# Patch embedding with weights and bias centred over channels, the bias as a one-row product, and loads in order of need

## The edit

The weights lose their mean over channels once, ahead of the first group, and so does the bias, so that the product comes out centred. The bias enters as a product of a row of ones (`unit`, one partition) with the centred bias, which opens the accumulation in PSUM. ScalarE squares out of PSUM; VectorE multiplies by the gain out of PSUM, and scales afterwards. GpSimd raises group n+1 to the power ahead of its wait for group n, and keeps only the addition of the offset. The loops are written out. VectorE starts with the first two images, `pew`, `ident`, `cols` and `rows`; the other two images and the remaining constants are loaded behind these. The memset of the pixels' padding is gone.

```diff
@@ -291,111 +279,145 @@
             px = part.enter_context(nc.sbuf_tensor("px", [TP, PAIRS, 4, 4 * (HW + GW)], F32))
             patches = part.enter_context(nc.sbuf_tensor("patches", [TP, GW, 16], F32))
             patchT = part.enter_context(nc.sbuf_tensor("patchT", [128, 2, TP], F32))
-            gained = part.enter_context(nc.sbuf_tensor("gained", [TP, GW, C], F32))
-            pew = part.enter_context(nc.sbuf_tensor("pew", [128, GW * C], F32))
+            pew = part.enter_context(nc.sbuf_tensor("pew", [128, GW, C], F32))
+            pemean = part.enter_context(nc.sbuf_tensor("pemean", [128, GW], F32))
+            bmean = part.enter_context(nc.sbuf_tensor("bmean", [1, 1], F32))
+            bias = part.enter_context(nc.sbuf_tensor("pebias", [1, GW, C], F32))
+            unit = part.enter_context(nc.sbuf_tensor("unit", [1, TP], F32))
+            moment = part.enter_context(nc.sbuf_tensor("moment", [TP, 2, 2, GW], F32))
+            G = PAIRS * GROUPS
+
+            def embed_group(n):
+
+                return group(n % 2, GW * (n // 2))
+
             with nc.Block() as block:
                 @block.sync
                 def _(e):
-                    for p in range(PAIRS):
+                    def load_images(p, signal):
                         for b in range(2):
                             e.dma_start(px[HW * b:HW * (b + 1), p, :, 0:4 * HW],
-                                             img[2 * p + b, 0].rearrange("(h i) w -> h i w", i=4)).then_inc(on["image_loaded"].sem, 16)
-                    e.dma_start(pew[:], d["pew"]).then_inc(on["image_loaded"].sem, 16)
-                    for to, src in loads:
+                                        img[2 * p + b, 0].rearrange("(h i) w -> h i w", i=4)).then_inc(signal.sem, 16)
+
+                    load_images(0, on["image_loaded"])
+                    e.dma_start(pew[:].rearrange("k w c -> k (w c)"), d["pew"]).then_inc(on["embedding_loaded"].sem, 16)
+                    for to, src in loads[0:3]:
+                        e.dma_start(to, src).then_inc(on["embedding_loaded"].sem, 16)
+                    load_images(1, on["late_image_loaded"])
+                    for to, src in loads[3:]:
                         e.dma_start(to, src).then_inc(on["constants_loaded"].sem, 16)
+                    e.wait_ge(on["constants_loaded"].sem, on["constants_loaded"].at(16 * (len(loads) - 3)))
 
                 @block.gpsimd
                 def _(e):
-                    e.memset(neghalf[:], -0.5).then_inc(on["cleared"].sem, 1)
-                    e.memset(px[:, :, :, 4 * HW:], 0.0).then_inc(on["cleared"].sem, 1)
-                    e.memset(sq[:, :, 0:1], EPS ** 2).then_inc(on["cleared"].sem, 1)
-                    e.memset(sq[:, :, C + 1:], EPS).then_inc(on["cleared"].sem, 1)
-                    e.memset(xr[:, PAIRS * HW:, :], 0.0).then_inc(on["cleared"].sem, 1)
+                    for i, (a, v) in enumerate(((neghalf[:], -0.5), (unit[:], 1.0), (sq[:, :, 0:1], EPS ** 2), (sq[:, :, C + 1:], EPS),
+                                                (xr[:, PAIRS * HW:, :], 0.0))):
+                        e.memset(a, v).then_inc(on["cleared"].sem, 1)
                     e.wait_ge(on["cleared"].sem, on["cleared"].at(5))
 
-                    def body(n, p, w, p1, w1):
-                        norm_gpsimd(e, n)
+                    def inverse_deviation(n):
+                        e.wait_ge(on["squares_summed"].sem, on["squares_summed"].at(n + 1))
+                        e.tensor_tensor(moment[:, n % 2, 1], moment[:, n % 2, 0], neghalf[:], ALU.pow).then_inc(on["rstd_ready"].sem, 1)
+
+                    inverse_deviation(0)
+                    for n in range(G):
+                        if n + 1 < G:
+                            inverse_deviation(n + 1)
                         e.wait_ge(on["normalised"].sem, on["normalised"].at(n + 1))
-                        e.tensor_tensor(gained[:], normed[:, p], row("peg"), ALU.mult).then_inc(on["gain_applied"].sem, 1)
-                        e.wait_ge(on["gain_applied"].sem, on["gain_applied"].at(n + 1))
-                        e.tensor_tensor(group(p, w), gained[:], row("pen"), ALU.add).then_inc(on["embedded"].sem, 1)
-                        e.wait_ge(on["embedded"].sem, on["embedded"].at(n + 1))
-                    loop_groups(e, body)
+                        e.tensor_tensor(embed_group(n), normed[:, n % 2], row("pen"), ALU.add).then_inc(on["embedded"].sem, 1)
+                    e.wait_ge(on["embedded"].sem, on["embedded"].at(G))
 
                 @block.vector
                 def _(e):
-                    e.wait_ge(on["image_loaded"].sem, on["image_loaded"].at(16 * 5))
-                    e.wait_ge(on["constants_loaded"].sem, on["constants_loaded"].at(16 * len(loads)))
-                    e.wait_ge(on["cleared"].sem, on["cleared"].at(5))
+                    def take_patches(n):
+                        if n < 2:
+                            loaded = on["late_image_loaded" if n else "image_loaded"]
+                            e.wait_ge(loaded.sem, loaded.at(32))
+                        e.wait_ge(on["patches_transposed"].sem, on["patches_transposed"].at(n))
+                        w = GW * (n // 2)
+                        e.tensor_copy(patches[:].rearrange("q w (i j) -> q w i j", i=4),
+                                      px[:, n % 2, :, 4 * w:4 * (w + GW)].rearrange("q i (w j) -> q w i j", j=4)).then_inc(on["patches_ready"].sem, 1)
+
+                    def apply_gain(n):
+                        e.wait_ge(on["squared"].sem, on["squared"].at(n + 1))
+                        e.wait_ge(on["normalised"].sem, on["normalised"].at(max(n - 1, 0)))
+                        e.tensor_tensor(cent[:, n % 2], bank[4 + n % 2][0:TP, :].rearrange("q (w c) -> q w c", c=C), row("peg"), ALU.mult
+                                        ).then_inc(on["gain_applied"].sem, 1)
+
+                    def scale(n):
+                        e.wait_ge(on["gain_applied"].sem, on["gain_applied"].at(n + 1))
+                        e.wait_ge(on["rstd_ready"].sem, on["rstd_ready"].at(n + 1))
+                        e.wait_ge(on["embedded"].sem, on["embedded"].at(max(n - 1, 0)))
+                        e.tensor_tensor(normed[:, n % 2], cent[:, n % 2], per_token(moment[:, n % 2, 1]), ALU.mult
+                                        ).then_inc(on["normalised"].sem, 1)
+
+                    step = on["weights_centred"]
+                    e.wait_ge(on["embedding_loaded"].sem, on["embedding_loaded"].at(16 * 4))
+                    take_patches(0)
+                    e.tensor_reduce(out=pemean[:], in_=pew[:], axis=AX, op=ALU.add).then_inc(step.sem, 1)
+                    e.tensor_reduce(out=bmean[:], in_=rows[0:1, ROWS.index("peb")], axis=AX, op=ALU.add).then_inc(step.sem, 1)
+                    e.wait_ge(step.sem, step.at(1))
+                    e.scalar_tensor_tensor(pew[:], pemean[:].unsqueeze(2).broadcast_to([128, GW, C]), -1.0 / C, pew[:], ALU.mult, ALU.add
+                                           ).then_inc(step.sem, 1)
+                    e.wait_ge(step.sem, step.at(2))
+                    e.scalar_tensor_tensor(bias[:], bmean[:].unsqueeze(2).broadcast_to([1, GW, C]), -1.0 / C,
+                                           rows[0:1, ROWS.index("peb")].unsqueeze(1).broadcast_to([1, GW, C]), ALU.mult, ALU.add
+                                           ).then_inc(step.sem, 1)
+                    take_patches(1)
+                    for n in range(G):
+                        e.wait_ge(on["squared"].sem, on["squared"].at(n + 1))
+                        e.tensor_reduce(out=moment[:, n % 2, 0], in_=sq[:, :, 1:C + 2], axis=AX, op=ALU.add).then_inc(on["squares_summed"].sem, 1)
+                        apply_gain(n)
+                        if n + 2 < G:
+                            take_patches(n + 2)
+                        if n:
+                            scale(n - 1)
+                    scale(G - 1)
                     for l in range(BLOCKS):
                         e.tensor_scalar(qbias[:, l:l + 1], col(f"qb{l}"), SCALE, None, ALU.mult).then_inc(on["qbias_ready"].sem, 1)
-
-                    def take_patches(n, p, w):
-
-                        e.wait_ge(on["patches_transposed"].sem, on["patches_transposed"].at(n))
-                        e.nop(nofuse=True)
-                        e.tensor_copy(patches[:].rearrange("q w (i j) -> q w i j", i=4),
-                                           px[:, p, :, bass.ds(4 * w, 4 * GW)].rearrange("q i (w j) -> q w i j", j=4)).then_inc(on["patches_ready"].sem, 1)
-
-                    def take(n, p, w):
-                        e.wait_ge(on["convolved"].sem, on["convolved"].at(n + 1))
-                        e.tensor_tensor(group(p, w), bank[4 + p][0:TP, :].rearrange("q (w c) -> q w c", c=C),
-                                             row("peb"), ALU.add).then_inc(on["conv_biased"].sem, 1)
```

(84 more changed lines are left out.)

## The computation

```python
def _layernorm(x, g, b):
    m = x.mean(-1, keepdims=True)
    v = ((x - m) ** 2).mean(-1, keepdims=True)
    return (x - m) * jax.lax.rsqrt(v + 1e-05) * g + b
h = jax.lax.conv_general_dilated(x, pe_w, (4, 4), 'VALID', dimension_numbers=('NCHW', 'OIHW', 'NCHW'))
h = h + pe_b[None, :, None, None]
t = h.reshape(B, C, H * W).transpose(0, 2, 1)
t = _layernorm(t, pe_ng, pe_nb)
for i, shift in enumerate((0, SHIFT)):
    ...
    t = _swin_block(t, p, shift, rpi, amask)
```

## The kernel as it stood

| what | before |
|---|---|
| median of three runs | 2407.26 us |
| the profiled execution | 2413.52 us, span 2411.7 us |
| share of the span: TensorE, VectorE, ScalarE, GpSimd | 84%, 71%, 58%, 54% |
| first 512-channel product of the embedding starts | 19.75 us |
| start of the next block | 106.4 us |
| from 30 to 60 us busy: TensorE, VectorE, ScalarE, GpSimd | 13.03, 21.32, 4.67, 23.37 us |
| granted clock of TensorE in that stretch | 1.00 |
| one VectorE sum, centring or scaling of a group (L220, L222, L227, L233) | 0.69 to 0.74 us |
| ScalarE's squares of a group (L242) | 0.63 us |
| mean of a 112x112 transpose from 112 rows to 128: L382, in the embedding; L1216, in the full attention | 444 ns; 274 ns |

### One profiled run, no edit

The page is one execution under the profiler, slowest core; times in us unless marked ns, Lnnn a source line. Parts: engine busy times, 40 slices in busy tenths (PEclk is TensorE's granted clock), DMA queues, the critical chain, the costliest instruction groups (busy, mean ns, idle before and its releaser), DMA issues. The chain is left out here.

```text
span 2411.7 us, 43972 instructions
## 1 busy us (share of the span) xinstructions
PE 2020.0 (84%) x15732; PEld 971.5 (40%) x15732; DVE 1703.2 (71%) x3403; ACT 1399.3 (58%) x2323; POOL 1312.6 (54%) x678
## 2 busy tenths in 40 slices
PE   3249999987489996796699899989989997899997
PEld 0034555533345553343333343334334333444443
DVE  4568999965779997776656666666666664677874
ACT  1146676755456764466466566666666655565664
POOL 4746666623466665423455555555545655365655
PEclk9999999989589997897699899999999998899999
DMA  1000000000000000000200000000000000000000
GB/s 26 4 0 2 0 0 0 0 4 5 0 2 0 0 0 0 5 1 14 54 1 1 1 1 1 1 1 1 1 1 1 1 1 14 1 13 9 13 9 16
DMA packets 8629, 12.07 MB, mean 5 GB/s; under 512 B 4071, under 2 KB 6172, under 8 KB 8252
## 3 DMA queue, kind: packets, MB, share of 16 engines
q1 hardware_dynamic: 8508, 10.48, 1.7%
HBM read 4.05 MB, written 3.21 MB: 3 GB/s over the span
## 5 line engine op out<-in xcount | busy, mean ns | idle before, releaser
L1319 POOL TENSOR_TENSOR store<-store,spread 128x896 f32<-128x896 f32 x224 | 459.2, 2087 | 376.2 <-ACT spread L1354 363.4
L547 POOL TENSOR_TENSOR kbd<-ksb,heads 64x3136 f32<-64x3136 f32 x70 | 387.5, 5535 | 224.1 <-ACT ksb L634 224.1
L1416 DVE TENSOR_TENSOR running<-bank,running 128x448 f32<-128x448 f32 x392 | 235.5, 622 | 137.8 <-PE bank L1170 85.0
L246 POOL TENSOR_TENSOR stat<-stat,neghalf 112x8 f32<-112x8 f32 x98 | 164.3, 1676 | 251.3 <-DVE stat L227 247.2
L1332 ACT COPY store<-bank 128x448 f32<-128x448 f32 x224 | 121.3, 542 | 214.7 <-PE bank L1170 152.6
L584 PE MATMUL bank<-kbd,qwin 113*64 113x392 f32 x1072 | 227.5, 530 | 0.5
L1170 PE MATMUL bank<-qp,kno 64*128 64x448 f32 x896 | 209.6, 587 | 14.8 <-ACT store L1334 9.4
L1170 PE MATMUL bank<-qp,kno_late 64*128 64x448 f32 x896 | 204.8, 576 | 11.1 <-ACT store L1334 7.2
L693 DVE TENSOR_REDUCE mx<-bank 128x8 f32<-128x392 f32 x268 | 149.9, 559 | 85.0 <-PE bank L584 84.6
L1338 ACT ACTIVATE store<-store 128x896 f32<-128x896 f32 x224 | 206.8, 971 | 3.8 <-POOL store L1319 3.8
L1235 PE MATMUL bank<-store,vst 128*64 128x448 f32 x896 | 196.9, 549 | 1.0 <-ACT store L1338 0.8
(11 more groups left out here) (187 smaller groups left out, 3827.0 us busy)
## 6 DMA issues: line engine op xcount, KB each, us to landing
out<-xr SPq DMA_DIRECT2D x28, 112.0 KB
kno<-kno SPq DMA_DIRECT2D x2, 784.0 KB, 7.3
kno_late<-kno_late SPq DMA_DIRECT2D x2, 784.0 KB, 7.2
px<-in_x SPq DMA_DIRECT2D x4, 196.0 KB
ew<-in_ew SPq DMA_DIRECT2D x3, 256.0 KB, 3.7
biasT<-in_ext SPq DMA_DIRECT2D x1, 704.0 KB
qwin<-in_ident SPq DMA_DIRECT2D x32, 9.4 KB
w<-in_w SPq DMA_DIRECT2D x6, 64.0 KB, 2.2
```

The lines of the kernel that those rows point to most:

```text
L246: e.tensor_tensor(stat[:, 1, :], stat[:, 2, :], neghalf[:], ALU.pow).then_inc(on["rstd_ready"].sem, 1)
L547: e.tensor_tensor(kbd[0:C, k], ksb[:, :, 0:WN].unsqueeze(2).broadcast_to([C, NW, NH, WN]), heads[:].unsqueeze(1).unsqueeze(3).broadcast_to ...
L1319: e.tensor_tensor(kept(U, k), kept(U, k), spread[:].unsqueeze(1).broadcast_to([128, 2, HALF]), ALU.add).then_inc(on["stored_shifted"].sem, 1)
L1416: last = e.tensor_tensor(running[:, half], M[:, half, 0:HALF], running[:, half], ALU.max)
```

## Measured

Faster: a run takes 0.91% less time than it did.

The kernel takes 2385.03 us (median of four, 2384.81 to 2388.67) against 2408.09 us (2405.42 to 2409.62): a ratio of 0.9909, interval 0.9892 to 0.9926. That is 23.1 us, where 34 were forecast. The profiled execution took 2384.92 us, its span 2383.0 us.

The account below looks back on a forecast made before the run. GpSimd's ring was taken to bound the patch embedding; variances from 21 us plus 47 us, then 4 us, end the block near 72 instead of 106 us, 34 us earlier: 2373 us, range 2365 to 2382 (8 in 10).

Parts of the forecast that it names:

- GpSimd's ring: Patch embedding before: power, VectorE's scaling, gain and addition wait on one another, about 5.8 us, 14 times; its loss shortens the kernel.
- A period of 3.6 us from one group to the next: Patch embedding after the change: likeliest time per group, 13 x 3.6 = 47 us from first to last variances.
- the forecast's own slow case: Patch embedding: TensorE's two products and transpose take 4.0 to 4.5 us a group if it stays as slow as before.
- TensorE quickens as it fills: Patch embedding: with a second product TensorE may speed up, to about half of 4.0 to 4.5 us a group.
- GpSimd alone needs 3.2 to 3.4 us: Patch embedding, per group: GpSimd keeps power 1.89 and addition 1.27 us plus small gaps.
- VectorE needs 3.0 us a group: Patch embedding: VectorE has four operations, three of 0.69 us and the copy of 0.90 us.
- VectorE starts near 13.5 us: Ahead of the first group: start 5 us earlier than 18.55 us, of which centring weights and bias takes back 1.7 us.
- The tail of power, scaling and addition is 4 us: End of the patch embedding: 4 us after the last variances at 68 us, so the block ends near 72 us.
- The way to a slower kernel: Patch embedding: products, squares, sum and gain in sequence, 6.5 us a group, block end near 110, kernel 2411 us; slower 0.01.

## Afterwards

### Why the prediction was right in direction and wrong in size

The main cause of the gain is that GpSimd's ring was broken: power, VectorE's scaling, gain, addition, and only then the next power, 5.8 us for each of 14 groups. With gain and order both put back, squares from PSUM, product for the bias, centring and loads left as changed, the ring returned at 5.09 us and the kernel took 2401.5 us instead of 2385.0, 16.5 us more. The kernel before took 2408.1 us beside the one and 2410.4 beside the other; measured against these, 14.2 of the gain of 23.1 us were gone. From VectorE's first copy to the next block it was 87.7 us before, 66.7 after the change and 83.1 with both put back, so 16.4 of 21.0 us. With the order alone put back it took 2386.2 us, with the gain alone put back 2389.5 us: either step alone nearly suffices, since TensorE's 4.14 us cover what is left of the ring (3.73 us) or of GpSimd's work (4.18 us).

The main cause of the miss (34 us forecast, 23.1 measured, 2385 us outside 2365 to 2382) is that TensorE became the bound and stayed at its lower clock. Step by step:

- **GpSimd's ring bounds the block, and the block's end passes through in full.** Right. The next block starts 23.7 us earlier, and the medians differ by 23.1 us.
- **A period of 3.6 us from one group to the next.** Wrong, and the largest part: 53.5 us from the first sum of squares to the last instead of 47, so 6.5 of the 10.7 us by which the block ended late. The forecast gave TensorE 4.0 to 4.5 us if it stayed slow and half if it quickened, GpSimd 3.2 to 3.4 us, and took 3.6 in between. No run had such a middle. TensorE stayed slow and set 4.14 us, which the forecast's own slow case had right. With the bias product left out the period was 2.83 us and the kernel took 2366.4 us; with the same product spread over 112 rows instead of one, so no less work for TensorE, a 512-wide product fell from 2.05 to 1.02 us, the period was 2.84 us, and the kernel took 2366.5 us.
- **TensorE quickens as it fills.** Wrong here. In the changed kernel TensorE had no pause from 24 to 76 us and its products stayed at 2.05 us. Half of that time it multiplied with a single row of the array. With 112 rows in that product it quickened within the first group, and later it was less busy (23.03 of 31 us). With that product left out, the other, of 128 rows, stayed at 2.02 us, with TensorE busy for 26.23 of 31 us and a pause in every group. So the one-row product kept TensorE slow where it worked without a pause, but filled rows alone did not release it; what does stays open. The Trainium skill, "TensorE: Matmul & The Clock Gate", Part 1, says that the array's clock is held at 1.2 GHz by default and that activity releases it to 2.4 GHz. The halved products agree with the two levels. In the changed kernel the clock was not released in 52 us without a pause; there page and measurement differ, and the measurement decides.
- **GpSimd alone needs 3.2 to 3.4 us.** Too high. With GpSimd as the bound it was 2.83 to 2.84 us: the power took 1.65 us, not 1.89, and consecutive records overlap by some 0.04 us where the forecast had added gaps.
- **VectorE needs 3.0 us a group.** It needed 2.3: its copy of pixels took 0.22 us where the forecast took over 0.90 from before. It was not the bound either way.
- **VectorE starts near 13.5 us.** It started at 15.98 us, 2.5 us later. The forecast took off the issue time of two images, 2.3 us, and left 3.1 us from the last issue to the start. The last load that VectorE needs is issued at 11.09 us, only 1.6 us earlier than before, and lands 4.9 us later. From the first copy to the first product it is 2.2 us (15.98 to 18.17), before the change 1.1 us (18.68 to 19.75), so the stretch with the centring is 1.1 us longer, where the forecast had 1.7, and the bias product ahead of the other adds 2 us. ScalarE's table load of 1.28 us, at 6.54 us before, now stands in that stretch too, at 16.81 us, so the 1.1 us cannot be put down to centring alone. The first sum of squares ended at 23.9 us instead of 21, 2.9 us of the 10.7. The order of loads is still worth what its start shows: with the old order, and all loads waited for, the start was 2.7 us later, the block's end 2.7 us later, and the kernel took 2387.7 us.
- **The tail of power, scaling and addition is 4 us.** It took 5.3 us, from 77.4 us to the next block, the remaining 1.3 us of the 10.7: the last scaling runs beside an addition of GpSimd and takes 1.69 us instead of 0.69.
- **The way to a slower kernel**, a product, squares, sum and gain one after another at 6.5 us a group, did not come about: groups alternate between two banks of PSUM, and the product of the next group runs (47.15 us) before the gain of this one is multiplied (48.65 us). TensorE never waited.

What is left of the 23.7 us when gain and order (16.4 us) and loads (2.7 us) are accounted for is 4.6 us. The written-out loops, the shorter power and the work that VectorE lost (adding the bias, the sum over channels, subtracting the mean) are the candidates, and no run separates them.

### What to carry to other kernels

When a ring through a slow engine is broken, price the next bound as a bound of its own and at the speed that the trace shows for that very stretch; when a clock has only two levels, give each its own time and its own chance in place of a mean between them. A one-row product costs TensorE the same 2 us as a full one (2.04 and 2.05 us), and here it also kept TensorE slow: with the bias spread over 112 rows, for the same result, the kernel was another 18.5 us faster. Where two steps each hide behind a third engine, undo them one at a time and together, or neither will seem to matter (from VectorE's first copy to the next block, 1.4 us for the order and 4.4 for the gain alone, 16.4 us together).

### What the runs showed of the hardware that was not expected

- The granted clock of the profile reads 1.00 from the trace's start, in a stretch where TensorE ran at half speed: eight transposes took 1.67 us under that 1.00 in the kernel before and 1.68 us under a recorded 0.50 in the kernel with the bias product over 112 rows. The Trainium skill, "TensorE: Matmul & The Clock Gate", Part 1, warns that recorded clock events on trn2 have been unreliable, to which this agrees. The duration of a repeated instruction is the safer reading: one 64x512 product (two records) took 2.07 us at 180.65 us and 1.12 us at 189.75 us in the kernel before, and the view gives 1.00 for both stretches.
- TensorE, quickened in the kernel with the bias product over 112 rows, lost the clock again after its last product at 56 us: 0.50 from 60 to 66 us, with no instruction of TensorE in that window, and still 0.50 from 80 to 120 us, when it was busy for 20.34 of 40 us with transposes. The 17 us by which that kernel's embedding ended earlier were kept all the same: it took 18.5 us less.
- GpSimd's power of a 112x8 tile took 1.65 us in the changed kernel and 1.89 us on average before. Before, it took 2.09 us where it began while VectorE's centring ran (66.12 us, inside 66.01 to 66.70) and 1.65 us where VectorE did nothing (100.80 us). VectorE's copy of pixels took 0.90 us before, where it began beside GpSimd's gain (34.58 us, inside 34.14 to 35.40), 0.22 us in the same kernel where it began with GpSimd idle (25.35 us), and 0.22 us after, where it runs beside the power (49.24 us, inside 48.81 to 50.46). The Trainium skill, "GPSIMD Engine Reference", 1. Specifications, says that GpSimd shares its SBUF interfaces with VectorE. Both differences agree with that; no run here isolates it, and an instruction that begins beside the other engine is not always longer.
